# A one-layer attention and expert kernel on eight cores: output projection of three row groups issued inside the last head pair's attention

### What does this kernel compute?

```python
def _L0_attn_ref(x, gamma, Wq, Wkv, W_bilinear, Wo):   # x: 4 x 4096 x 1024, f32
    xn = x * gamma                                     # x comes in normed
    q, k, v = heads(xn @ Wq), *split_heads(xn @ Wkv)   # 16 heads of 64
    q, k = rotary(q) * 64 ** -0.5, rotary(k)
    kt = jnp.einsum('bhnd,hde->bhne', k, W_bilinear)
    attn = softmax(jnp.einsum('bhid,bhjd->bhij', q, kt))
    return merge(jnp.einsum('bhij,bhjd->bhid', attn, v)) @ Wo

def _L0_ffn_ref(x, W1, b1, W2, b2, Wg, bg):            # 8 experts, hidden 2048
    w, idx = top_k(xt @ Wg.T + bg, 2); w = softmax(w)
    h = relu(einsum('td,ehd->eth', xt, W1) + b1[:, None, :])
    y = einsum('eth,eoh->eto', h, W2) + b2[:, None, :]
    return einsum('eto,te->to', y, comb(idx, w))

x = x + _L0_attn_ref(layernorm(x))
x = x + _L0_ffn_ref(layernorm(x))
```

### What does the change do?

The two blocks become one. The last 89 of the last pair's 128 steps each take a quarter of a unit (128 rows x 512 columns) of the output projection; seven more quarters follow behind the last step, and the fourth row group is projected after that. Its matmuls are 64 rows wide, in pairs. Residual add and norm sums of these rows run on VectorE in the same steps, the output weights and the residual rows are loaded and ten of sixteen stores to `out` are issued ahead of the normed rows. The norm keeps eight buffers in place of four, and the transposes two PSUM banks. The expert-weighted second bias and its matmuls go; instead each expert tile gathers its second bias row to 128 partitions and adds it before the weight is applied.

```diff
+O_STEP = (NPAIR - 1) * 128 + 32 + 7
...
-        with nc.Block("attn") as blk:
+        with nc.Block("layer") as blk:
...
+                e.wait_ge(p_mm, last_use(NPAIR - 1))
+                for m in range(16):
+                    e.dma_start(out=r_res[m][:], in_=x_roll[m * 128:(m + 1) * 128, :]
+                                ).then_inc(r_in[m // 4], 16)
...
+                base_out(0, 10)
+                normed_out(0)
+                base_out(10, 12)
+                normed_out(1)
+                normed_out(2)
+                base_out(12, 16)
+                normed_out(3)
...
+                        if k == 1 and p == 6:
+                            e.wait_ge(av_mm, 6 * 128)
+                            e.dma_start(out=r_wo, in_=wo[:]).then_inc(wo_in, 16)
...
+                def b2_g(t):
+                    if t:
+                        e.wait_ge(yb_ok, 4 * t)
+                    e.indirect_dma_start(
+                        out=e_b2, out_offset=None, in_=b2[:],
+                        in_offset=bass.IndirectOffsetOnAxis(ap=t_ie[:, t:t + 1], axis=0),
+                        bounds_check=last_row, oob_is_err=False).then_inc(b2_in, 16)
...
+                def o_part(k, c0, c1):
+                    m, oh = k // 2, k % 2
+                    if c0 == 0 and k >= 2:
+                        e.wait_ge(res_ok, k - 1)
+                    if c0 == 0 and k % 8 == 0:
+                        e.wait_ge(ao_ok, 29 + k // 8)
+                    bank = pb[6 + k % 2] if k < 24 else pb[k % 2]
+                    for c in range(c0, c1):
+                        for hf in range(2):
+                            t0 = c * OWN + m * 128 + hf * 64
+                            r = e.matmul(bank[hf * 64:hf * 64 + 64, :], a_aoT[:, t0:t0 + 64],
+                                         r_wo[:, c * D + oh * 512:c * D + (oh + 1) * 512],
+                                         start=(c == 0), stop=(c == 7))
+                    if c1 == 8:
+                        r.then_inc(wo_mm, 1)
...
+                    if n >= O_STEP:
+                        rows_part(n)
                     if n % 4 == 3:
                         sums(n)
...
-                warm(e)
-                e.wait_ge(wo_in, 16)
...
-                o_proj(0)
-                o_proj(1)
+                for n in range(NSTEP, O_STEP + 96):
+                    rows_part(n)
                 turn_gate(0)
-                o_proj(2)
+                rows_unit(24, 28)
+                turn_gate(1)
                 ranks(0)
-                base(0)
-                turn_gate(1)
-                o_proj(3)
+                rows_unit(28, 32)
                 ranks(1)
-                base(1)
                 turn_gate(2)
                 ranks(2)
-                base(2)
                 turn_gate(3)
                 ranks(3)
-                base(3)
...
+                roots(0, 2)
+                normed(0, 1)
+                normed(1, 1)
+                roots(2, 3)
+                normed(2, 2)
+                e.preload_act_table(AF.Exp)
                 power(0)
                 power(1)
+                e.preload_act_table(AF.Sqrt)
+                roots(3, 4)
+                normed(3, 3)
...
+                def added(k):
+                    m, oh = k // 2, k % 2
+                    if k % 8 == 0:
+                        e.wait_ge(r_in[k // 8], 64)
+                    e.wait_ge(wo_mm, k + 1)
+                    bank = pb[6 + k % 2] if k < 24 else pb[k % 2]
+                    e.tensor_tensor(out=r_res[m][:, oh * 512:(oh + 1) * 512],
+                                    in0=r_res[m][:, oh * 512:(oh + 1) * 512],
+                                    in1=bank, op=ALU.add).then_inc(res_ok, 1)
+                    if oh:
+                        e.wait_ge(res_ok, 2 * m + 2)
+                        e.bn_stats(sr3[:, m, 0:6], r_res[m][:, 0:512])
+                        r = e.bn_stats(sr3[:, m, 6:12], r_res[m][:, 512:1024])
...
+                    at = (2, 3, 4, 5) if p == NPAIR else (3, 6, 9, 12)
...
+                    if n >= O_STEP and last_group(n)[1] == 6:
+                        added(last_group(n)[0])
...
-                            e.tensor_scalar(
-                                out=e_y[t % 2][:, s * D + oh * 512:s * D + (oh + 1) * 512],
-                                in0=pb[3 + 2 * s + oh], scalar1=e_lst[t % 4][:, 2 * s + 1:2 * s + 2],
-                                scalar2=None, op0=ALU.mult).then_inc(y_ok, 1)
+                            e.tensor_tensor(out=y[:, oh * 512:(oh + 1) * 512], in0=pb[3 + 2 * s + oh],
+                                            in1=e_b2[:, oh * 512:(oh + 1) * 512], op=ALU.add
+                                            ).then_inc(yb_ok, 1)
+                    for s in range(2):
+                        y = e_y[t % 2][:, s * D:(s + 1) * D]
+                        e.wait_ge(yb_ok, 4 * t + 2 * s + 2)
+                        e.tensor_scalar(out=y, in0=y, scalar1=e_lst[t % 4][:, 2 * s + 1:2 * s + 2],
+                                        scalar2=None, op0=ALU.mult).then_inc(y_ok, 1)
```

More of the change, by code:

```diff
@@ L257, in last_use, with over @@
                 USE[("m", p, 3)], USE[("v", 0, 15)] if p == 0 else 0)
-        with nc.Block("attn") as blk:
+        def over(off, fit):
+            A.off = off
+            r = fit()
+            return r
+        r_res = over(xT_off, lambda: [A.f32(D) for _ in range(16)])
+        r_wo = over(v_off, lambda: A.bf16(8 * D))
+        r_xn = (over(k_off, lambda: [A.bf16(D) for _ in range(4)])
+                + over(sin_off, lambda: [A.bf16(D) for _ in range(4)]))
+        r_x2T = over(wqk_off, lambda: A.bf16(8 * 512))
@@ new lines, in build_nc @@
+        e_b2 = over(q_off, lambda: A.f32(D))
+        A.off = cos_off
+        g_st = A.f32(16 * 12)
+        g_mv = A.f32(32)
+        g_rs = A.f32(48)
+        g_lg = A.f32(32)
+        g_mx = A.f32(32)
+        g_ix = A.f32(32).bitcast(U32)
+        g_if = A.f32(8)
+        g_o1 = [A.f32(32) for _ in range(2)]
+        g_o2 = [A.f32(32) for _ in range(2)]
+        g_oh = A.bf16(32)
+        g_cum = A.bf16(40)
+        g_ev = [A.f32(4) for _ in range(2)]
+        g_w = [A.f32(8) for _ in range(4)]
@@ new lines, in build_nc @@
+        g_tmp = A.f32(64)
+        g_sf = A.f32(8)
+        g_slot = [A.f32(8).bitcast(U32) for _ in range(4)]
+        g_pay = [A.f32(16) for _ in range(4)]
+        t_cnt = A.f32(8)
+        t_nt = A.f32(8)
+        t_inc = A.f32(8)
+        t_et = A.f32(NT)
+        t_ts = A.f32(NT)
+        t_a = A.f32(NT)
+        t_sm = A.f32(NT)
+        t_nv = A.f32(NT)
+        t_wd = A.f32(NT * 3).bitcast(mybir.dt.int32)
+        t_il = A.f32(NT * 2).bitcast(U32)
+        t_iw = A.f32(NT * 4).bitcast(U32)
@@ new lines, in build_nc @@
+        t_ib = A.f32(NT).bitcast(U32)
+        t_ie = A.f32(NT).bitcast(U32)
+        t_big = A.f32(NT * 8)
+        t_bg2 = A.f32(NT * 8)
+        e_lst = [A.f32(4) for _ in range(4)]
+        e_tok = [A.f32(2).bitcast(U32) for _ in range(4)]
+        e_b1 = [A.f32(16) for _ in range(2)]
+        assert A.off <= sin_off, (A.off, sin_off)
+        A.off = xT_off
+        e_h = [A.bf16(16 * TS) for _ in range(2)]
+        e_xT = [A.bf16(8 * TS) for _ in range(2)]
+        e_x = [A.bf16(2 * D) for _ in range(2)]
@@ new lines, in build_nc @@
+        e_y = [A.f32(2 * D) for _ in range(2)]
+        assert A.off <= xT_off + 12 * 4096, A.off
+        e_w1 = over(ao_off, lambda: [A.bf16(4 * D) for _ in range(NR)])
+        e_w2 = over(v_off, lambda: [A.bf16(4 * D) for _ in range(NR)])
+        pbU = PB[:, 3072:3584].bitcast(BF16)
+        wo_in, lst_st, base_st = sem("wo_in"), sem("lst_st"), sem("base_st")
+        x2_st = [sem("x2_st0"), sem("x2_st1")]
+        r_in = [sem(f"r_in{i}") for i in range(4)]
+        wo_mm, res_ok = sem("wo_mm"), sem("res_ok")
@@ new lines, in build_nc, with col @@
+        xg_in = [sem(f"xg_in{i}") for i in range(2)]
+        b1_in = [sem(f"b1_in{i}") for i in range(2)]
+        w1_in = [sem(f"w1_in{i}") for i in range(NR)]
+        w2_in = [sem(f"w2_in{i}") for i in range(NR)]
+        xT_mm, xT_ok, m1_mm, h_ok, m1_q, m2_q, m2_mm, y_ok, sc_in = (
+            sem("xT_mm"), sem("xT_ok"), sem("m1_mm"), sem("h_ok"), sem("m1_q"), sem("m2_q"),
+            sem("m2_mm"), sem("y_ok"), sem("sc_in"))
+        def col(ap, w):
+            return ap.rearrange("p (a b) -> p a b", b=w)
@@ L260, in _, with last_group @@
+        def last_group(n):
+            s = n - O_STEP
+            return s // 4, s % 4 * 2
+        with nc.Block("layer") as blk:
             @blk.sync
@@ new lines, in x_g @@
+                def x_g(t):
+                    e.wait_ge(tok_ok, t + 1)
+                    if t >= 2:
+                        e.wait_ge(xT_mm, 2 * (t - 1))
+                    for s in range(2):
+                        e.indirect_dma_start(
+                            out=e_x[t % 2][:, s * D:(s + 1) * D], out_offset=None, in_=x2d[:],
```

(214 more changed lines are left out.)

670 lines of the change are left out of this document (178 added, 492 removed).

### Where does the old version spend its time?

One profiled execution on the slowest core, in us unless ns is written; L12 is line 12 of the kernel. 1 busy time (PEld: TensorE's weight loads), 2 busy tenths in 40 slices (PEclk: granted clock), 3 DMA queues, 4 the chain that ended last, 5 costly groups with the idle time before them and its releaser, 6 DMA issues. The chain is left out here.

```text
span 2289.3 us, 37802 instructions; the slowest of 8 cores (2241.4 to 2289.3 us)
## 1 busy us (share of the span) xinstructions
PE 1859.6 (81%) x15673; PEld 856.6 (37%) x15742; DVE 824.0 (36%) x1855; ACT 1309.9 (57%) x1498; POOL 489.5 (21%) x476
## 2 busy tenths in 40 slices
PE   3467999999999999999988765530999889898852
PEld 2252332323323233233222223310666556565632
DVE  4654635546355463553622135450111110111111
ACT  4346999999999999999999912100221212222222
POOL 2001000010000100000000001122445554555553
PEclk9688999999999999999999976655899899999965
DMA  7333333344333444333323263399366663775534
GB/s 207 100 95 77 74 68 75 73 85 79 70 75 72 83 75 76 76 72 76 82 56 74 56 178 46 31 112 192 89 185 164 178 210 56 203 203 119 140 57 65
DMA packets 76057, 234.95 MB, mean 103 GB/s; under 512 B 31576, under 2 KB 44488, under 8 KB 65232
## 3 DMA queue, kind: packets, MB, share of 16 engines
q0 software_dynamic: 45360, 179.88, 35.9%
q1 hardware_dynamic: 30528, 52.68, 10.9%
HBM read 384.74 MB, written 104.28 MB: 214 GB/s over the span
## 5 line engine op out<-in xcount | busy, mean ns | idle before, releaser
L558 ACT ACTIVATE arena<-PB,arena 128x1024 bf16<-128x1024 f32 x1024 | 1059.6, 1148 | 90.9 <-PE PB L465 83.8
L1172 ACT ACTIVATE arena<-PB,arena 128x256 bf16<-128x256 f32 x368 | 148.4, 477 | 597.9 <-issue 404.0
L465 PE MATMUL PB<-arena 64*128 64x512 bf16 x2048 | 400.5, 388 | 46.7 <-ACT arena L558 32.1
L477 PE MATMUL PB<-arena 128*64 128x512 bf16 x2048 | 411.1, 403 | 8.5 <-DVE arena L699 7.7
L1113 PE MATMUL PB<-arena 128*128 128x0 bf16 x2944 | 277.2, 244 | 76.1 <-issue 58.5
L1113 PEld LDWEIGHTS PB<-arena 128*128 128x128 bf16 x2944 | 233.7, 101 | 118.2 <-issue 79.9
L1088 PE MATMUL PB<-arena 128*128 128x0 bf16 x1472 | 268.3, 335 | 4.9 <-issue 4.8
L381 PE MATMUL PB<-arena 128*64 128x512 bf16 x1536 | 259.2, 390 | 0.7 <-DVE arena L619 0.7
L465 PEld LDWEIGHTS PB<-arena 64*128 64x128 bf16 x2048 | 98.1, 93 | 405.1 <-issue 212.6
L477 PEld LDWEIGHTS PB<-arena 128*64 128x64 bf16 x2048 | 109.6, 106 | 234.2 <-issue 224.2
L1390 DVE COPY arena<-PB 128x1024 bf16<-128x1024 bf16 x46 | 31.8, 691 | 445.8 <-PE PB L1071 401.7
(11 more groups left out here) (149 smaller groups left out, 1510.6 us busy)
## 6 DMA issues: line engine op xcount, KB each, us to landing
w1b<-w1t POOLq DMA_DIRECT2D x32, 1024.0 KB, 8.7
w2b<-w2t POOLq DMA_DIRECT2D x32, 1024.0 KB, 9.0
arena<-x_roll SPq DMA_DIRECT2D x48, 512.0 KB, 8.2
arena<-arena SPq DMA_DIRECT2D x384, 32.0 KB, 1.9
out<-arena SPq DMA_DIRECT2D x16, 512.0 KB
arena<-wqk POOLq DMA_DIRECT2D x8, 512.0 KB, 11.5
x2d<-arena SPq DMA_DIRECT2D x16, 256.0 KB
arena<-wv POOLq DMA_DIRECT2D x4, 512.0 KB, 7.0
```

Source lines behind the costliest of these rows:

```text
L465: r = e.matmul(pb[(n % 2) * 2 + hp], a_k[p % 2][hp * 64:(hp + 1) * 64, j * 128:(j + 1) * 128], a_q[p % 2][hp * 64:(hp + 1) * 64, c * 512:( ...
L477: r = e.matmul(pb[4][hp * 64:hp * 64 + 64, :], a_v[p // 2 % 2][:, v0 + hp * 64:v0 + hp * 64 + 64], a_p[:, (n % NP) * 1024 + hp * 512:(n % ...
L558: e.activation(out=a_p[:, (n % NP) * 1024:(n % NP + 1) * 1024], in_=PB[:, (n % 2) * 1024:(n % 2 + 1) * 1024], func=AF.Exp, bias=s_bias[:, ...
L1172: r = e.activation(out=e_h[t % 2][:, hf * TS:(hf + 1) * TS], in_=pb[(8 * t + n) % 3][:, hh * TS:(hh + 1) * TS], func=AF.Relu, bias=e_b1[t ...
```

### What were the times without the change?

| | |
|---|---|
| median of three runs | 2285.34 us |
| profiled execution: time, span | 2291.18 us, 2289.3 us |
| spans of the cores | 2241.4 to 2289.3 us |
| granted clock of the cores | 0.899 to 0.906 |
| PE, ACT, DVE, POOL busy (slowest core) | 1859.6, 1309.9, 824.0, 489.5 us |
| exponentials (L558) | 1024, busy 1059.6 us |
| output projection (L975), chain's share of the span | 3% |
| expert matmuls (L1088, L1113), chain's share of the span | 8%, 6% |

### What did the forecast say?

It took ScalarE to bound the last attention pair with little TensorE room, TensorE and VectorE alternately the middle, TensorE the experts. Sum: 2285 + 13 (attention) - 144 (middle) + 4 (experts) = 2158 us, range 2120 to 2200.

### Faster or slower?

Change in run time: -3.7%.

The changed kernel takes 2194.3 us (2186.25 to 2216.68; median of three executions) against 2282.55 us (2271.11 to 2300.23; median of four) for the kernel before: ratio 0.9628, 95% interval 0.9512 to 0.9744. It is faster, and by less than forecast: 88 us where 127 were expected.

What follows compares the result with a forecast made beforehand.

Steps and rivals of the forecast that it cites:

- loaded steps of attention: Last attention pair: 89 steps carrying output projection matmuls rise to 1.11 to 1.25 us each, adding 10 to 20, say 13 us.
- middle: Between the last exponential and the first rows turned for the experts: 289 us become 145, 144 us less.
- experts: Expert stage, 685 us bound by TensorE: bias gather and two more VectorE passes a tile lie beside it, plus 4 us.
- the weight load goes: Between attention and experts: the 26 us for the output weight load disappear.
- the last pair has little room on TensorE: End of attention: steps run at about 1.01 us with ScalarE busy nearly throughout, leaving TensorE little room for added matmuls.
- Up to the last list scatter: Between attention and experts: of 187 us from output weights landed to last list scatter issued, about 95 us remain.
- the landing of the lists: After the last list scatter: the 41 us wait ends behind stores of `out`; with ten of sixteen early, 15 us.
- the gathers: Before the first expert tile: gathers of the first rows stay at 35 us.
- the bias gather lies beside TensorE's work in the expert stage: Expert stage: TensorE bounds it, the second-bias gather and two more VectorE passes a tile run alongside; plus 4 us.
- The way to a slower kernel: Engines stall each other in attention, 1.7 us a step, and bias gathers delay every expert tile's weights 5 us: 2361 us; slower 0.02.

### Why was the prediction right, and its gain 39 us too large?

The kernel became 88 us faster, 2194.3 us in place of 2282.55 (median of three of its four executions; over all four it is 2205.49). The main cause is the shorter stretch between attention and the first expert tile, 281 us before and 144 after (median of the cores). Most of it was taken apart by runs. With the output projection of three row groups put outside attention again, it was 47.2 us longer. With the four rounds of second-bias matmuls and adds left out of the kernel before, it was 25.5 us shorter. With the early stores to `out` put back to the end, lists and first rows came 26 us later, and the kernel took 2219.6 us; landing and first rows together had lost 23. Of the 114 us that the stretch up to the last list scatter lost, this leaves 41. In the trace of the kernel before 30 us pass on the slowest core from the last exponential (1310.9 us) to the first projection (1340.9 us), behind the load of the output weights, and they are gone after; this is read from the traces, and no run shows it alone. The other 11 us, with eight norm buffers, two banks for the transposes and another order, were not separated.

The forecast against this, term by term (stages by the median of the cores):

| term | forecast | measured |
|---|---|---|
| loaded steps of attention | +13 | +19 |
| weight load placed inside attention | 0 | +9 to +19, median +16 |
| rest of attention | 0 | +3 |
| middle | -144 | -137 |
| experts | +4 | +7, of which about 6 by the gather |
| whole span, median core | -127 | -94 |
| slowest core, device time | -127 | -88 |

The step that failed is "the weight load goes". The forecast counted its 26 us as gone and put no cost on its new place. But it was moved in among the 32 KB swaps of the pair's projections, and these do have a waiter. On one core the swap that TensorE's work hung on landed after 20.6 us, where the median of the swaps is 2.1; TensorE's longest wait for one was 5 to 16 us over the eight cores, and while it stood its granted clock fell to 0.50 (1.2 GHz) on the core of that swap. Attention grew by 9 to 19 us. With the load issued 64 steps later, behind the last swap, this was gone on all eight cores, attention ended 17.5 us earlier, and the kernel took 2185.21 us. The Trainium skill, "DMA: Bandwidth & Descriptors", section "Queues, rings and completion order", says that each DMA engine takes turns between its queues by packets, and drains a whole packet of about 9 to 17 descriptors before it switches. That a small swap waits behind a large load is in line with this, but the length of the wait does not follow from it: the swap landed some 8 us after the load itself, and no run here counts the packets.

The loaded steps were put at 1.11 to 1.25 us, 10 to 20 us in all, and the sum took 13. They took 1.22 us, with TensorE busy all the time, against 1.0 when ScalarE set the pace: 19 us more, on every core. With the projection outside attention these 19 us were gone. The reasoning that the last pair has little room on TensorE was right; the term was taken too small, 13 for 19. The half-width matmuls are not to blame: with whole ones a step took 1.32 us. The Trainium skill, "TensorEngine Tiling (Array Packing)", section "Theoretical Speedup", gives up to 2x for a dimension of up to 64, so by it two halves side by side cost what one whole matmul does. The trace agrees: four halves take 0.53 us to the next matmul and two whole ones 0.54. What made the step longer with whole ones is 0.10 us in front of them, where the form of the array changes from 128*64 to 128*128.

The middle was right in its parts. Up to the last list scatter 95 us were forecast, once the weights are there, and 97.7 us were measured from the last exponential. For the landing of the lists 15 us were forecast and 10.4 measured. The reason given, that they end behind the stores to `out`, holds: with all stores last the landing took 31.2 us again. For the gathers 35 were forecast and 35.9 measured.

That the bias gather lies beside TensorE's work in the expert stage was nearly right: gather and adds cost about 6 us, not 4. VectorE waited 23 us for the gather on one core. The way to a slower kernel that the forecast named (1.7 us a step, every tile's weights held back by 5 us) did not come about: the loaded steps averaged 1.22 us, and 23 tiles lost 7 us together.

That the time lies inside the forecast range, 6 us below its upper end, is in part luck: the range had no term for the load. What is left between the 94 us of the median core and the 88 us of the device time is small. The slowest core is 33 us behind the median one in the execution profiled before and 39, 21 and 34 us in three executions after. In the one profiled after it is 57 us, which comes up in the expert stage and was not explained.

### What carries over to other kernels?

A load that is moved off the critical path has to be priced at its new place: look which small transfers with a waiting engine are in flight there, and issue it behind the last of them. Work moved into a stage that another engine bounds is free only up to the room of its own engine: TensorE was busy for 84 of 100 us of the last pair already, and of 47 us moved there 19 came back. And when small transfers are late, look at what big stores are queued before them that could have gone earlier.

### What did the hardware show that was not expected?

With a load of 2 MB with conversion from f32 to bf16 in flight, issued by GpSimd, a 32 KB transfer of another queue landed 20.6 us after its issue (median of these transfers 1.9 to 2.1), some 8 us after the load itself. Lists written in 8-byte pieces landed 31 us after the last issue with 8 MB of stores queued beside them, and after 10 us when ten of the sixteen stores had been issued earlier. Between two pairs of 512-column matmuls on TensorE it is 0.24 us from start to start when both are of the form 128*64, and 0.34 us when the second is of the form 128*128, at the full granted clock: a change of the form of the array cost 0.10 us in this stream, so one 128-wide matmul in place of two halves made a step with two of them longer, though it streams no longer than they do.
